# Causal attention with rotary positions: projections made transposed, rotated halves placed by DMA, the maximum subtracted by VectorE for two heads at once

## The edit

The projection's product is transposed: weights are the stationary operand, so that queries and keys come out with the head's dimensions on partitions, even and odd halves in two banks of `proj`. Four chunks a batch (`GROUPS`: keys, then three query groups) are multiplied by tables of 176 positions, added by GpSimd, and put into `qT` and `kT` by 36 small DMAs a batch (`place`). No transposes of rotated rows and no copies of them are left. Attention runs six units of four heads; the scores lie in four banks (`sc4`). VectorE takes the maximum and subtracts it, for two heads in one instruction, and ScalarE takes one exponential for both. Denominators are products with ones beside those with the values, and the division (`divide`) follows on the output, with reciprocals of 128 x 176. The first norm's weight is multiplied into the projection's weights once. The residual is written in four parts during the stage.

```diff
+            def place(b, n):
+                g, u = GROUPS[n], b % 2
+                sp.wait_ge(s_rot, NGR * b + n + 1)
+                wait(sp, s_sc2, NPU * (b - 1))
+                for e in range(2):
+                    for half in range(2):
+                        to = slice(HD * e + 32 * half, HD * e + 32 * half + 32)
+                        if g == NKV:
+                            for h in range(NKV):
+                                sp.dma_start(kT[to, u, h, :], rot[32 * h:32 * h + 32, n % 2, half, :]).then_inc(s_placed[g], 16)
+                        else:
+                            for m in range(2):
+                                lo = HD * e + 32 * m
+                                sp.dma_start(qT[to, u, g, m, :], rot[lo:lo + 32, n % 2, half, :]).then_inc(s_placed[g], 16)
...
+                pool.tensor_tensor(rot[0:w, k, 0, :], turn_c[0:w, k, 0, :], turn_s[0:w, k, 1, :], ALU.add)
+                pool.tensor_tensor(rot[0:w, k, 1, :], turn_c[0:w, k, 1, :], turn_s[0:w, k, 0, :], ALU.add).then_inc(s_rot, 1)
...
+            def exponent(b, s):
+                w = (T, S)[s // NKV]
+                for e in range(2):
+                    act.wait_ge(s_shift, NUNIT * b + 2 * s + e + 1)
+                    x = pr[:, s % 2, e, 0:2 * w]
+                    act.activation(x, x, ACT.Exp).then_inc(s_pr, 1)
...
+            def rope(b, n):
+                x, w, k = (1, KW, n % 2) if GROUPS[n] == NKV else (0, QW, n % 2)
...
+                src = proj[0:w, :, 0:S]
+                dve.tensor_tensor(turn_c[0:w, k], src, turn[0:w, x, 0, :].unsqueeze(1).broadcast_to([w, 2, S]), ALU.mult)
+                dve.tensor_tensor(turn_s[0:w, k], src, turn[0:w, x, 1:3, :], ALU.mult).then_inc(s_turn, 1)
+            def peak(b, s):
...
+                src = sc4[0:T, 2 * (s % 2):2 * (s % 2) + 2, 0:2 * w].rearrange("p e (m t) -> p e m t", m=2)
+                ch.link(dve.tensor_reduce(top[:, s % 2], src, AX, ALU.max))
...
+                for e in range(2):
+                    dve.tensor_tensor(pr[:, s % 2, e, 0:2 * w].rearrange("p (m t) -> p m t", m=2), src[:, e],
+                                      top[:, s % 2, e, :].unsqueeze(2).broadcast_to([T, 2, w]), ALU.subtract).then_inc(s_shift, 1)
+            def divide(b, s):
+                j, g = s // NKV, s % NKV
+                dve.wait_ge(s_pv, NPU * b + s + 1)
+                if g == 0:
+                    wait(dve, s_wo, 2 * b - 1 + j)
+                ch.link(dve.reciprocal(rden[:], o_bank[:, S:2 * S]))
+                dve.tensor_tensor(oT[:, j, 2 * g:2 * g + 2, :], o_bank[:, 0:S].rearrange("p (m t) -> p m t", m=2),
+                                  rden[:].rearrange("p (m t) -> p m t", m=2), ALU.mult).then_inc(s_oT, 1)
...
+                for c in range(2):
+                    pe.matmul(proj[0:w, c, 0:S], w3[:, c, lo:lo + w], xrT[:, u, c, :], start=True, stop=False, skip_group_check=True)
...
+                for m in range(2):
+                    for e in range(2):
+                        lo = HD * e
+                        ins = pe.matmul(sc4[0:T, 2 * (s % 2) + e, m * w:(m + 1) * w], qT[lo:lo + HD, u, g, m, j * T:(j + 1) * T],
+                                        kT[lo:lo + HD, u, g, 0:w], start=False, stop=m == 1, skip_group_check=True)
...
+            def weigh(b, u, s):
...
+                wait(pe, s_oT, NPU * b + s)
+                for den in range(2):
+                    for blk in range(j + 1):
+                        for e in range(2):
+                            src = pT[:, PBUF[q], e * S:(e + 1) * S] if j == 0 else pT[:, PBUF[q - 1 + e], blk * S:(blk + 1) * S]
+                            ins = pe.matmul(o_bank[HD * e:HD * e + HD, den * S:(den + 1) * S],
+                                            ones_v[:] if den else val[:, u, blk, g * HD:(g + 1) * HD],
+                                            src, start=blk == 0, stop=blk == j, skip_group_check=True)
+                ins.then_inc(s_pv, 1)
...
+                for s in range(NPU):
+                    if s >= 2:
+                        divide(b, s - 2)
+                    elif prev is not None:
+                        divide(prev, NPU + s - 2)
+                    if 1 <= s <= NGR and nxt is not None:
+                        rope(nxt, s - 1)
+                    peak(b, s)
...
+                    masks(b, s)
+                    if nxt is not None:
+                        if 1 <= s <= NGR:
+                            project2_halves(nxt, 1 - u, s - 1)
+                        if s == 5:
+                            values_halves(nxt, 1 - u)
+                    scores2(b, u, s)
+                    last = (b, u, s - 1) if s else (prev, 1 - u, NPU - 1)
+                    if last[0] is not None:
+                        transpose_p(last[0], last[2])
+                    fill(b, u, s, prev, nxt, group)
+                    if last[0] is not None:
+                        if last[2] >= NKV:
+                            transpose_p(last[0], last[2], 1)
+                        weigh(*last)
```

More of the change, by code:

```diff
@@ L100, in sem @@
             return ctx.enter_context(nc.semaphore(name))
-        bank = [ctx.enter_context(nc.psum_tensor(f"bank{i}", [128, 512], F32)) for i in range(5)]
-        proj = ctx.enter_context(nc.psum_tensor("proj", [128, 3, 512], F32))
+        sc4 = ctx.enter_context(nc.psum_tensor("sc4", [128, 4, 512], F32))
+        proj = ctx.enter_context(nc.psum_tensor("proj", [128, 2, 512], F32))
+        spare_bank = ctx.enter_context(nc.psum_tensor("spare_bank", [128, 512], F32))
+        o_bank = ctx.enter_context(nc.psum_tensor("o_bank", [128, 512], F32))
+        bank = [sc4[:, i, :] for i in range(4)] + [spare_bank]
         H = sb_in(ctx, "H", [T, NT, D])
@@ L345, in build @@
         block = ctx.enter_context(nc.Block())
-        TX1, Q1A, Q1B, SC1A, SC1B = bank
+        Q1A, Q1B, SC1A, SC1B, TX1 = bank
         R1 = [proj[:, 0, :], proj[:, 1, :]]
-        O1 = proj[:, 2, :]
+        O1 = o_bank
         Q1 = [Q1A, Q1B]
@@ L353, in build @@
         NU1 = len(UNITS1)
[L355 to L362, removed]
+        NPU = 2 * NKV
+        NUNIT = 2 * NPU
+        NPART = 3 * NKV
+        GROUPS = (NKV, 0, 1, 2)
+        NGR = len(GROUPS)
+        PLACED = (16 * 8, 16 * 8, 16 * 8, 16 * 4 * NKV)
+        last_part = lambda s: s + 1 if s < NKV else NKV + 2 * (s - NKV) + 2
+        PBUF = (0, 1, 2, 3, 0, 1, 2, 3, 0)
         NPAIR = B // 2
-        WE_EARLY, WE_ALL = 16 * 4, 16 * 6
-        PT2, O2, MISC, SC2A, SC2B = bank
-        SC2 = [SC2A, SC2B]
+        WE_EARLY, WE_ALL = 16 * (2 + NEARLY), 16 * (4 + NEARLY)
+        PT2 = spare_bank
         GATE = [bank[3], proj[:, 0, :]]
-        UP = [bank[4], proj[:, 1, :]]
+        UP = [spare_bank, proj[:, 1, :]]
         @block.sync
@@ new lines, in _, with residual_rows @@
+            orow = out.rearrange("b t d -> t b d")
+            Hv = H[:].rearrange("p (b h) d -> p b h d", h=2)
+            def residual_rows(b):
+                sp.wait_ge(s_hadd, 2 * b + 8)
+                for h in range(2):
+                    n = min(T, KEEP - T * h)
+                    sp.dma_start(orow[T * h:T * h + n, b:b + 4, :], Hv[0:n, b:b + 4, h, :]).then_inc(SM["base"], 16)
+            for b in range(B):
+                for n in range(NGR):
+                    place(b, n)
+                if b == 2:
+                    sp.wait_ge(s_x3, B)
+                    sp.wait_ge(s_rs2, B)
+                if 2 <= b < 2 + NEARLY:
+                    lo, hi = (b - 2) * EW3, (b - 1) * EW3
+                    sp.dma_start(wgu[:, lo:hi], a["wgu"][:, lo:hi]).then_inc(SM["we"], 16)
+                if b in (6, 10, 14):
+                    residual_rows(b - 6)
@@ L582, in batch, with dispatch @@
[L582 to L590, removed]
+            def dispatch(g, u, j):
+                for p in range(2):
+                    pool.indirect_dma_start(out=rows_d, out_offset=bass.IndirectOffsetOnAxis(ap=slot[:, u, p, j:j + 1], axis=0),
+                                            in_=send[:, u, j, :],
+                                            in_offset=None).then_inc(s_rows[u], 16)
@@ L591, in batch @@
+            def batch(b, prev, nxt, group=None, gu=0):
                 if nxt is not None:
                     rotate(nxt, 0)
+                if prev is not None:
+                    norm3(prev)
+                    stream(prev, 1)
                 if group is not None:
[L594 to L597, removed]
+                    wait_apart(pool, SM["slot"], group + 1)
+                    dispatch(group, gu, 0)
@@ L598, in batch @@
                 if nxt is not None:
                     rotate(nxt, 1)
+                if group is not None:
+                    dispatch(group, gu, 1)
+                if nxt is not None:
                     rotate(nxt, 2)
+                if group is not None:
+                    dispatch(group, gu, 2)
+                if nxt is not None:
+                    rotate(nxt, 3)
+                stream(b, 0)
```

(189 more changed lines are left out.)

420 lines of the change are left out of this document (132 added, 288 removed).

## The program it belongs to

```python
NQ, NKV, HD, HID = 12, 3, 64, 192          # 4 query heads share each key head
def attention(x, w_qkv, w_out):            # x: (16, 175, 192)
    q, k, v = jnp.split(x @ w_qkv, [NQ * HD, (NQ + NKV) * HD], axis=-1)
    # reshaped to heads
    q, k = apply_rope(q, cos, sin), apply_rope(k, cos, sin)
    k, v = jnp.repeat(k, 4, axis=2), jnp.repeat(v, 4, axis=2)
    scores = jnp.einsum('bhqd,bhkd->bhqk', q, k) / jnp.sqrt(HD)
    scores = jnp.where(causal, scores, finfo.min)
    attn = jax.nn.softmax(scores, axis=-1)
    return jnp.einsum('bhqk,bhkd->bhqd', attn, v) ... @ w_out
h = x + attention(rms_norm(x, norm1_w), w_qkv, w_out)
out = h + moe_ffn(rms_norm(h, norm2_w))    # router, top 2 of 16 experts
```

## The kernel as it stood

| | us |
|---|---|
| median of 3 runs (lowest, highest) | 1109.05 (1108.17, 1112.81) |
| profiled execution, its own time | 1108.02 |
| its span | 1106.2 |
| TensorE matmul busy over the span | 956.8 |
| VectorE busy | 632.6 |
| ScalarE busy | 450.2 |
| GpSimd busy | 425.2 |
| TensorE busy in 300 to 330 | 30.00 of 30 |
| TensorE busy in 740 to 780 | 39.11 of 40 |
| TensorE busy in 800 to 820 | 0.46 of 20 |

### Profiler output for the unedited kernel

How to read it: one execution, slowest core, us unless ns; L and a number is a source line. 1 busy time by engine, 2 the same in 40 slices (tenths; PEclk the granted TensorE clock), 3 DMA queues, 4 the chain that set the end, 5 groups by cost and what they waited for, 6 DMA issues and landing times.

```text
span 1106.2 us, 24126 instructions
## 1 busy us (share of the span) xinstructions
PE 956.8 (86%) x6808; PEld 687.7 (62%) x6809; DVE 632.6 (57%) x2132; ACT 450.2 (41%) x1666; POOL 425.2 (38%) x569
## 2 busy tenths in 40 slices
PE   0049989999999999999999999999508999999994
PEld 0038878888677777777776777777404655555552
DVE  4477844555676787868785587877432333233231
ACT  3121211211455555555554455555203444444441
POOL 3146852423422234444442344443331333333333
PEclk9999988999999999999996899999758999999997
DMA  3421244000050000000000000000245222222320
GB/s 100 131 83 49 59 114 168 0 0 0 2 215 1 2 7 11 9 8 11 11 11 7 5 11 11 11 11 12 56 121 166 43 43 44 41 42 43 45 36 4
DMA packets 40464, 48.16 MB, mean 44 GB/s; under 512 B 10011, under 2 KB 37136, under 8 KB 39524
## 3 DMA queue, kind: packets, MB, share of 16 engines
q1 hardware_dynamic: 24452, 34.68, 9.9%
q0 software_dynamic: 14784, 11.86, 6.5%
q10 hardware_dynamic: 1152, 0.80, 0.3%
HBM read 31.60 MB, written 17.26 MB: 44 GB/s over the span
## 4 chain that ended last, share of the span: by engine, by line
PE 58%; DMA 21%; issue 6%; DVE 6%; SPq 5%; POOL 2%; POOLq 1%; ACT 1%; DVEq 0%; ACTq 0%
DMA out<-ys,stream_rows 18%; PE proj L1452 12%; PE bank L1474 10%; PE bank L1516 6%; PE bank L1496 5%; PE bank L1370 4%; PE bank L1483 4%; PE bank L1347 4%; PE proj L1459 3%; PE proj L1393 3%; PE bank L1470 2%; SPq L377 2%; PE proj L1382 2%; SPq L440 2%; PE bank L1533 1%
## 5 line engine op out<-in xcount | busy, mean ns | idle before, releaser
L632 POOL DMA_INDIRECT out<-ys,stream_rows x60 | 92.8, 1547 | 192.2 <-DVE ys L1305 150.4
L556 POOL TENSOR_TENSOR rot<-rope_c,rope_s 88x320 f32<-88x320 f32 x96 | 82.3, 857 | 201.7 <-DVE rope_s L1113 199.6
L1452 PE MATMUL proj<-wqkv,xrT 96*88 96x384 f32 x384 | 146.6, 506 | 0.7 <-ACT xrT L711 0.7
L732 ACT ACTIVATE pr<-bank,shift 88x88 f32<-88x88 f32 (+1 forms) x384 | 137.1, 365 | 18.6 <-DVE shift L1123 18.5
L1474 PE MATMUL bank<-qkT 64*88 64x88 f32 (+1 forms) x768 | 126.8, 293 | 0.0
L741 ACT COPY pT<-bank 88x352 f32<-88x352 f32 (+1 forms) x160 | 67.1, 420 | 138.2 <-PE bank L1483 137.6
L1121 DVE TENSOR_REDUCE mx<-bank 88x2 f32<-88x352 f32 (+1 forms) x160 | 77.3, 483 | 59.5 <-PE bank L1474 52.9
L1474 PEld LDWEIGHTS bank<-qkT 64*88 64x88 f32 x768 | 87.0, 156 | 19.9 <-issue 6.4
L1305 DVE TENSOR_SCALAR ys<-bank,wv_ 128x192 f32<-128x192 f32 x60 | 25.1, 418 | 125.1 <-DMA out<-ys,stream_rows 124.4
L1132 DVE TENSOR_TENSOR pr<-pr,rden 88x352 f32<-88x352 f32 (+1 forms) x160 | 79.9, 499 | 6.0 <-DVE rden L1130 0.6
L1665 PEld LDWEIGHTS bank<-wdn,hT 128*128 128x128 f32 x360 | 56.8, 189 | 41.6 <-issue 41.6
(11 more groups left out here) (201 smaller groups left out, 1929.5 us busy)
## 6 DMA issues: line engine op xcount, KB each, us to landing
stream_rows<-rows_d SPq DMA_DIRECT2D x60, 98.0 KB, 1.9
wgu<-in_wgu SPq DMA_DIRECT2D x2, 2880.0 KB, 13.7
wdn<-in_wdn SPq DMA_DIRECT2D x2, 2304.0 KB, 11.8
wgu<-in_wgu SPq DMA_DIRECT2D x2, 1728.0 KB, 8.5
X<-in_x SPq DMA_DIRECT2D x4, 750.0 KB
all_scores<-scores_d SPq DMA_DIRECT2D x4, 488.3 KB
H<-sorted_d SPq DMA_DIRECT2D x8, 132.0 KB
out<-H SPq DMA_DIRECT2D x1, 1056.0 KB
```

The lines of the kernel that those rows point to most:

```text
L556: pool.tensor_tensor(rot[:, c % 2, 0:QKW], rope_c[:, c % 2], rope_s[:, c % 2], ALU.add)
L632: pool.indirect_dma_start(out=out.rearrange("b t d -> (b t) d"), out_offset=bass.IndirectOffsetOnAxis(ap=xg[:, slot, D:D + 1].bitcast(I32) ...
L732: ins = act.activation(pr[:, k % 2, n * w:(n + 1) * w], SC2[k % 2][0:T, n * w:(n + 1) * w], ACT.Exp, bias=shift[:, k % 2, n:n + 1], scale= ...
L1452: ins = pe.matmul(proj[0:T, g, 0:GW], xrT[:, u, k, j * T:(j + 1) * T], wqkv[:, k, g, :], start=k == 0, stop=k == 1)
```

## On the chip

New time over old: 1.0848, so slower.

The kernel became slower: 1203.92 us (median of 4 runs, 1195.17 to 1210.08) against 1108.61 us before; the ratio is 1.0848, with an interval of 1.0761 to 1.0935. The profiled execution took 1210.08 us, the slowest of the four; its span is 1208.2 us. A few executions of the kernel before were over 1.5% above its fastest, and the medians given for it from here on leave them out.

What follows compares the result with a forecast made beforehand. TensorE bound attention before; VectorE would take over, at 30 us a batch with waits against about 31: 16 times 1 us gained, the first batch about 6 us later, about 5 us saved at the end. Predicted 1092 us, range 1040 to 1138.

Steps and rivals of the forecast that it cites:

- strongest case: Attention stage: a 1.8 us reciprocal couples with TensorE's waits to 33 us a batch, kernel 1140 us; slower had chance 0.30.
- Score products in the two halves of the rows: Attention scores on TensorE: products alternating between the two halves of the rows were expected to overlap; no separate size given.
- The reciprocal of 176 elements: Attention division on VectorE: 1.3 to 1.8 us each, six times a batch, from 6.3 to 9.5 ns an element.
- the product behind it: Attention division on VectorE: about 0.33 us; with the reciprocal 9.6 to 12.8 us a batch, against 6.6 for today's shares.
- Rotation: VectorE in attention: falls from 6.6 to about 4.2 us a batch, as eight operations of 352 elements.
- Reduction and subtraction: VectorE in attention: come to 9.3 us a batch, from 6.9; a reduction of 352 takes 520 ns.
- The step that failed: Attention batch period: VectorE needs 26.5 to 29.5 us; with its waits for TensorE at the single output bank, 30 us.
- waits for the single bank of transposed probabilities: Attention on TensorE: some 3 us a batch on top of its 24 to 27 us.
- The first batch: Start of the attention stage: the first batch starts about 6 us later.
- The early writing of the residual: End of the attention stage: writing the residual early saves about 5 us.
- The small DMAs that place the rotated rows: Attention: 36 DMAs a batch, 0.42 us of issue each by estimate from the first loads, staying under the period.
- The way to slower: Attention stage: reciprocal of 1.8 us coupling with TensorE's waits, 33 us a batch, kernel 1140 us; slower had chance 0.30.

## Looking back

### Why the prediction was wrong

The forecast was 1092 us with a range of 1040 to 1138 us; the kernel took 1203.92 us. That it would be slower had been given a chance of 0.30, and its strongest case, 1140 us, was still 64 us short.

**The main cause.** The changed attention makes TensorE and VectorE wait for each other, and TensorE's clock falls in the gaps. A batch (one of the sixteen sequences) took 30.7 us before, with TensorE busy throughout at full clock. With the gaps filled and the clock full, a batch of the changed kernel takes 35.1 us in the mean; as it is, with the clock at 0.84 from 400 to 800 us, it takes 38.7 us. Filling the gaps with thrown-away products alone brought the kernel from 1203.9 to 1160.8 us with the clock at 1.00 (a smaller fill, with the clock at 0.96, to 1164.1 us); replacing the wide reciprocal by a copy alone brought 1165.2 us; both together, with a fill smaller than either, 1117.0 us, beside 1108.8 us for the kernel before on the same chip. So two causes of about 40 us each make nearly all of the loss of 95 us: the 1.25 us reciprocals that hold VectorE, and the fall of the clock in the waits. They are not wholly apart: with the copy alone the clock rose too, from 0.84 to 0.90. The 40 us for the clock are more likely too few than too many, since the fill is work too.

**The sizes were nearly right.** TensorE was put at 24 to 27 us a batch: a batch at full clock has 26.6 to 27.1 us of it. Score products in the two halves of the rows were expected to overlap, and did: those of 176 columns took 121 ns of busy time a record (30.0 us for 248) where they had taken 211 ns (60.9 us for 288). The reciprocal of 176 elements was put at 1.3 to 1.8 us from reciprocals of 2 to 16 elements; it takes 1.25 us, and the product behind it 0.34 us (0.33 forecast). Rotation takes eight operations of about 0.515 us, 4.1 us (4.2 forecast). Reduction and subtraction are 9.3 us, as forecast: three reductions each of 0.510 and 0.883 us, six subtractions each of 0.332 and 0.515 us. VectorE has 24.7 us in a batch without a router group (every second batch carries the router's steps) and 28 to 29 us in one with it, in the mean 26.8 us (276.9 us in 400, by batches of 38.67 us); 26.5 to 29.5 us were forecast. The terms of the forecast add up to 1094 us from the 1109.05 us of before, not to 1092, and a batch at full clock took 30.7 us and not 31; neither matters beside the loss.

**The step that failed** was the one from these sums to a period: "VectorE then needs 26.5 to 29.5 us. With its waits for TensorE ... I expect 30 us a batch". It took the larger engine's work and put one or two microseconds on top. Two things were missing.

First, the waits. Each engine runs its program in order, and the banks are shared: the output bank is written for the next unit only when VectorE has divided the last one, and the banks of the projections also serve the router's transposes. Where VectorE is late by a reciprocal, TensorE stands, and later VectorE stands for TensorE: from 400 to 800 us TensorE stood 24.6 us for the rotation ahead of the router's transposes and 11.0 us for the divided output, VectorE 32.5 us for the output bank and 34.4 us for the output projection. At full clock with the gaps filled the batches without a router group take 32.4 us (25.4 us of VectorE's work) and those with one 35.8 us (28.0 us of it), 7 to 8 us over VectorE's own work; the fill is in these periods, but a batch without a router group and without fill takes 32.1 us as well. About 3 us of waits for the single bank of transposed probabilities had been named, but they were put on TensorE's account and not on the common chain. They are there: from 400 to 800 us 34 waits of about 0.61 us for ScalarE's copy in some ten batches, 2 us a batch.

Second, the clock. The forecast used TensorE's durations as measured while the engine was full, and took its speed for given. The trace of before held the warning: there TensorE stood for 1.63 us once, at 588 us, and its windows show 1.2 GHz from 592 until about 617 us.

```profile
589.79 0.51 PE L1526 MATMUL bank<-ident,mrow 88*96 88x88 f32 x4 [1.63 <-DVEq L1139]
592.00:596.00 4.00, 4.00 (x26) 3.38 (x25) 2.74 (x9) 2.35 (x14) 2.65 (x4) 0.50 0.05 13
```

In the changed kernel the gaps come in every batch (about 0.6 us several times, 1 to 4 us ahead of the router's transposes) and the clock is 0.84 over the stage. With a pause of 1.4 us put into each batch of the kernel before, the time rose by about 54 us for 22.5 us of pauses. Some 18 us of that fell into the stage's second batch, where the clock had dropped ahead of the first pause; the thirteen batches behind it lost 33.0 us for 18.7 us of pauses. The Trainium skill, "TensorE: Matmul & The Clock Gate", section "What's actually happening", says that the throttled state is the default and that activity releases it; these traces agree, with half speed behind many of the gaps, though not behind every one, in a stage that otherwise keeps TensorE busy.

**The terms beside it.** The first batch was forecast to start 6 us later, and the stage's first two batches lost 9.6 us (52.4 us against 42.8 us up to the third batch's transposes); the clock there is 0.70 from 300 to 320 us, where it was 1.00 before. The early writing of the residual was forecast to save 5 us, and the end became 11 us shorter: from the last transposes of the router's rows to the end of the kernel it is 301.4 us instead of 312.5 us. No run undid the early writing alone, so that it is the whole cause is not shown. TensorE's wait for the first expert's rows became shorter, first in the kernel before, then in the changed one:

```profile
832.66 0.66 PE L1626 MATMUL bank<-ident,stream_rows 128*128 128x128 f32 x2 [32.20 <-DMA stream_rows<-rows_d]
```

```profile
931.89 0.66 PE L1689 MATMUL sc<-ident,stream_rows 128*128 128x128 f32 x2 [18.25 <-DMA stream_rows<-rows_d]
```

The small DMAs that place the rotated rows were put at 0.42 us of issue each, within the period. They took 0.62 to 0.67 us each in their queue, about 23.4 us a batch, still within it, and bind little: TensorE's waits for them are 3.3 us in the whole kernel, by the profile's group of score products, 3.18 us of it in one wait at the stage's start. The way to slower had been seen as a reciprocal of 1.8 us; it was faster than that, and the kernel got slower still, since the coupling and the clock did the damage.

What is left open: the remaining 8 us of the run with both parts removed (there TensorE waits 6.5 us for the small DMAs, and GpSimd 21.0 us between 400 and 800 us), and how much of the 3 to 4 us between batches without and with a router group would go if the router's steps were spread as they were before. Neither was tried.

### What to carry to other kernels

A change that takes work off a full TensorE and gives it to the engine that it waits for must be judged by the chain through both, unit by unit, and not by the larger of two sums: here 27 us of TensorE and 27 us of VectorE made 35 us at full clock, with the gaps filled. When TensorE stops being full, its durations of before no longer hold; look in the trace for what the clock did behind the gaps that are already there, and price the new gaps with it. A wide reciprocal on the path on which the banks come free costs by its length and by the gaps that it makes: replaced by a copy, it gave back 39 us, and the clock rose from 0.84 to 0.90. Moving it off that path is the thing to try; no run here did.

### What the runs showed of the hardware

In the kernel before with one pause of 1.3 to 1.6 us a batch, eleven of sixteen pauses were followed by about 3 us at 1.2 GHz and three by none; in the changed kernel a gap of 3.6 us was followed by some 6 us. The length of a single gap did not settle it: the changed kernel ran at full clock from 320 to 388 us with gaps of up to 1.01 us, and then fell to 0.50 behind gaps of 0.63 and 0.54 us. Thrown-away products kept the clock at 1.00 over 400 us and made the changed kernel 43 us faster.

VectorE's reciprocal costs 6.3 ns an element (250 ns for 88 x 16, 1254 ns for 128 x 176), where a reduction costs 1.06 ns (510 ns for 88 x 352, 883 ns for 88 x 704). The Trainium skill, "VectorE: DVE Perf Modes", section "First, the fixed hardware budget", says that reciprocal is an iterative division with a repeat count of 8; the trace shows about six times the cost of an ordinary element.
